# A four-stage layer kernel: operands loaded in an earlier stage, a polynomial with one operation a term, down products moved by a slot

### Which function is being tuned?

```python
x = x + gated_delta(layernorm(x), w_qkv, w_z, w_b, w_a, w_out, conv_w, dt_bias, A_log, norm_weight)
x = x + routed_ffn0(layernorm(x), classifier_w, bias, gate_w, up_w, down_w)
x = x + attention(layernorm(x), w_attn, w_proj)        # 16 heads of 16, causal
x = x + routed_ffn1(layernorm(x), gate_w, w1, w2, w3, sw1, sw2, sw3)

# gates of gated_delta, for 32 heads and 1024 tokens
beta = sigmoid(x @ w_b)
g = -exp(A_log) * softplus(x @ w_a + dt_bias)

# routed_ffn0: 8 routed experts of width 128 and 4 that pass x on; each token takes the
# 2 of 12 with the highest softmax + bias, weights times 1.5
# routed_ffn1: 16 routed experts of width 176, each token takes 2; and a shared expert of width 352
y = sum over the 2 experts e of (silu(t @ w1[e].T) * (t @ w3[e].T)) @ w2[e].T * weight_e
z = (silu(t @ sw1.T) * (t @ sw3.T)) @ sw2.T
```

### What was edited?

The operands of the gates and of the first router are issued in the first norm's block, behind x and the constants. The attention's weights and mask are issued in the first expert layer's block, behind its first two experts. The polynomial takes one `scalar_tensor_tensor` a term where it took a multiply and an add. In the delta rule TensorE and ScalarE wait for fewer of GpSimd's memsets. In the sorted tiles, TensorE's slot runs gate and up of tile t, turn of x of t+1, down of t-2, turn of h of t-1, and VectorE takes y of t-2 ahead of hT of t-1.

```diff
@@ -122,12 +124,17 @@
         block = ctx.enter_context(nc.Block())
 
         if load:
-            x_dram, cst_dram = load
+            x_dram, cst_dram, w_ab_dram, dt_bias_dram, a_log_dram, router_dram, bias_dram = load
 
             @block.sync
             def _(sp):
                 sp.dma_start(k.x[:], x_dram.rearrange("b (c p) d -> p (b c) d", p=P)).then_inc(loaded, 16)
                 sp.dma_start(k.cst[:], cst_dram).then_inc(loaded, 16)
+                sp.dma_start(k.w_ab[:], w_ab_dram.rearrange("(k p) n -> p k n", p=P)).then_inc(k.s_gates, 16)
+                sp.dma_start(k.dtb[:], dt_bias_dram.partition_broadcast(P)).then_inc(k.s_gates, 16)
+                sp.dma_start(k.alog[:], a_log_dram.partition_broadcast(P)).then_inc(k.s_gates, 16)
+                sp.dma_start(k.router0[:], router_dram.rearrange("(k p) e -> p k e", p=P)).then_inc(k.s_router0, 16)
+                sp.dma_start(k.bias0[:], bias_dram.partition_broadcast(P)).then_inc(k.s_router0, 16)
 
         @block.vector
...
-        @block.sync
-        def _(sp):
-            sp.dma_start(w_ab[:], w_ab_dram.rearrange("(k p) n -> p k n", p=P)).then_inc(loaded, 16)
-            sp.dma_start(dtb[:], dt_bias_dram.partition_broadcast(P)).then_inc(loaded, 16)
-            sp.dma_start(alog[:], a_log_dram.partition_broadcast(P)).then_inc(loaded, 16)
-
         @block.tensor
         def _(pe):
-            pe.wait_ge(loaded, 48)
+            pe.wait_ge(k.s_gates, 48)
             for n in range(NT):
                 for kt in range(KT):
...
+            dve.wait_ge(k.s_gates, 48)
             link(dve.tensor_tensor(a[:], ps_ab[:, :, HV:], over(dtb[:], 1, NT), ALU.add))
-            link(dve.tensor_scalar(absa[:], a[:], -1.0, None, ALU.mult))
-            dve.tensor_tensor(absa[:], absa[:], a[:], ALU.max).then_inc(absd, 1)
+            dve.scalar_tensor_tensor(absa[:], a[:], -1.0, a[:], ALU.mult, ALU.max).then_inc(absd, 1)
 
             dve.tensor_scalar(bcl[:], ps_ab[:, :, 0:HV], -80.0, None, ALU.max).then_inc(bneg, 1)
...
@@ -261,11 +261,10 @@
             link(dve.tensor_tensor(s[:], s[:], e[:], ALU.mult))
             link(dve.tensor_tensor(s2[:], s[:], s[:], ALU.mult))
             terms = 9
-            link(dve.tensor_scalar(poly[:], s2[:], 2.0 / (2 * terms + 1), 2.0 / (2 * terms - 1), ALU.mult, ALU.add))
-            for n in range(terms - 2, -1, -1):
-                link(dve.tensor_tensor(poly[:], poly[:], s2[:], ALU.mult))
-                link(dve.tensor_scalar(poly[:], poly[:], 2.0 / (2 * n + 1), None, ALU.add))
-            link(dve.tensor_tensor(poly[:], poly[:], s[:], ALU.mult))
+            link(dve.tensor_scalar(poly[:], s2[:], 2.0 / (2 * terms + 1), None, ALU.mult))
+            for n in range(terms - 1, 0, -1):
+                link(dve.scalar_tensor_tensor(poly[:], poly[:], 2.0 / (2 * n + 1), s2[:], ALU.add, ALU.mult))
+            link(dve.scalar_tensor_tensor(poly[:], poly[:], 2.0, s[:], ALU.add, ALU.mult))
             link(dve.scalar_tensor_tensor(sp_[:], a[:], 0.0, poly[:], ALU.max, ALU.add))
             dve.wait_ge(ea_ready, 1)
...
@@ -710,7 +709,7 @@
 
         @block.scalar
         def _(act):
-            act.wait_ge(s_zero, N_ZERO)
+            act.wait_ge(s_zero, 2)
 
             def conv_r(at, j):
                 q = j % 2
@@ -1061,8 +1060,6 @@
 
         @block.tensor
         def _(pe):
-            pe.wait_ge(s_zero, N_ZERO)
-
             def fill(at, name):
 
                 b, n = on_bank(at, name)
@@ -1145,6 +1142,8 @@
                     pe.wait_ge(s_merged[h], 3 * at.H + l)
                 else:
                     pe.wait_ge(s_Y, 16 * NB * (at.H + 1))
+                    if isinstance(at.H, int):
+                        pe.wait_ge(s_zero, N_ZERO)
                 rows = slice(0, HALF if l else P)
                 for u in range(HU):
...
@@ -1312,6 +1310,7 @@
         def _(sp):
             for s in range(2):
                 sp.dma_start(w[s][:], w_dram[s]).then_inc(s_w[s], 16)
+            ahead(sp)
             with sp.Fori(0, PAIRS - 1) as i:
                 for s in range(2):
                     nxt, done = sp.snap(2 * i + (s + 2)), sp.snap(ND * (2 * i + s + 1))
@@ -1321,7 +1320,7 @@
 
         @block.tensor
         def _(pe):
-            pe.wait_ge(loaded, 16 * (1 + (bias_dram is not None)))
+            pe.wait_ge(k.s_router0, 32)
             for n in range(NT):
                 for kt in range(KT):
...
@@ -1363,9 +1362,6 @@
 
         @block.scalar
         def _(act):
-            act.dma_start(router[:], router_dram.rearrange("(k p) e -> p k e", p=P)).then_inc(loaded, 16)
-            if bias_dram is not None:
-                act.dma_start(bias[:], bias_dram.partition_broadcast(P)).then_inc(loaded, 16)
             act.wait_ge(shifted, 1)
             act.activation(ex[:], lg[:], ACT.Exp).then_inc(exped, 1)
...
@@ -1625,14 +1619,14 @@
             for t in range(1, NTILES + 2):
                 if t < NTILES:
                     who_is[t] = number(t)
+                if t < NTILES:
+                    gate_up(t, who_is[t])
+                if t + 1 < NTILES and routed(t + 1):
+                    turn_x(t + 1)
                 if t >= 2:
                     down(t - 2, who_is[t - 2])
-                if t < NTILES:
-                    gate_up(t, who_is[t])
                 if t <= NTILES:
                     turn_h(t - 1)
-                if t + 1 < NTILES and routed(t + 1):
-                    turn_x(t + 1)
 
         @block.scalar
         def _(act):
@@ -1729,10 +1723,10 @@
             for t in range(NTILES + 2):
                 if t < NTILES:
                     times(t)
+                if t >= 2:
+                    take_y(t - 2)
                 if 0 <= t - 1 < NTILES:
                     take_h(t - 1)
-                if t >= 2:
-                    take_y(t - 2)
             for n in range(NT):
                 if n % GROUP == 0:
...
+class AttnIn:
+
+
+    def __init__(self, k, ctx):
+        nc = k.nc
+        self.w, self.wp, self.mask = (ctx.enter_context(nc.sbuf_tensor(f"at_{n}", shape, F32)) for n, shape in
+                                      (("w", [P, AW_COLS]), ("wp", [P, KT, D]), ("mask", [P, S + 1])))
+        self.s_w, self.s_wp, self.s_mask = (ctx.enter_context(nc.semaphore(f"at_{n}")) for n in ("w", "wp", "mask"))
...
@@ -1861,11 +1863,6 @@
 
         @block.sync
         def _(sp):
-            first = KT * 2 * P
-            sp.dma_start(w[:, 0:first], w_dram[:, 0:first]).then_inc(s_w, 16)
-            sp.dma_start(mask[:], mask_dram).then_inc(s_mask, 16)
-            sp.dma_start(w[:, first:QK_COLS], w_dram[:, first:QK_COLS]).then_inc(s_wr, 16)
-            sp.dma_start(wp[:], wp_dram.rearrange("(k p) n -> p k n", p=P)).then_inc(s_wp, 16)
             sp.dma_start(ex.router[:], router_dram.rearrange("(k p) e -> p k e", p=P)).then_inc(ex.s_router, 16)
             for e in EXPERT_LOADS:
...
@@ -1913,7 +1910,7 @@
             def v(j, _):
                 ps = bank_free("v", j, 0)
                 if j == 0:
-                    pe.wait_ge(s_wv, 16)
+                    pe.wait_ge(s_w, 16)
                 for t in range(2):
                     n = 2 * j + t
                     for kt in range(KT):
@@ -1925,10 +1922,6 @@
             def proj(which, at):
                 Q, b = at
                 ps = bank_free("proj", which, at)
-                if Q:
-                    pe.wait_ge(s_wr, 16)
-                else:
-                    pe.wait_ge(s_w, 16)
                 for kt in range(KT):
                     w0 = wcol(kt, Q, "qk".index(which))
                     mm = pe.matmul(ps[:], w[:, w0:w0 + P], k.xnT[:, kt, b * S:(b + 1) * S], start=(kt == 0),
@@ -2013,8 +2006,6 @@
 
         @block.scalar
         def _(act):
-            act.dma_start(w[:, QK_COLS:], w_dram[:, QK_COLS:]).then_inc(s_wv, 16)
-
             def v_take(j, _):
                 if j == 0:
...
+            with nc.sbuf_tensor("w_ab", [P, KT, 2 * HV], F32) as k.w_ab, nc.sbuf_tensor("dtb", [P, HV], F32) as k.dtb, \
+                    nc.sbuf_tensor("alog", [P, HV], F32) as k.alog:
+                phase_norm(k, "n0", tuple(d[n] for n in ("in_x", "in_cst", "in_w_ab", "in_dt_bias", "in_a_log",
+                                                         "in_router0", "in_router_bias")))
+                phase_gates(k, sc)
+            phase_delta(k, sc, d["in_w_head"], d["in_w_out"], d["in_norm_w"])
+        ain = AttnIn(k, k.ctx)
+
+        def load_attn(sp):
+            sp.dma_start(ain.w[:], d["in_attn"]).then_inc(ain.s_w, 16)
+            sp.dma_start(ain.mask[:], d["in_mask"]).then_inc(ain.s_mask, 16)
+            sp.dma_start(ain.wp[:], d["in_proj"].rearrange("(k p) n -> p k n", p=P)).then_inc(ain.s_wp, 16)
+
+        phase_norm(k, "n1")
+        phase_moe(k, MOE0, d["in_moe0"], load_attn)
+        phase_norm(k, "n2")
+        ex = Experts(k)
+        phase_attn(k, ain, ex, d["in_moe1"], d["in_router1"])
+        phase_norm(k, "n3")
```

(48 more changed lines are left out.)

### Where does the old version spend its time?

How to read it: one execution, slowest core, us unless ns; L and a number is a source line. 1 busy time by engine, 2 the same in 40 slices (tenths; PEclk the granted TensorE clock), 3 DMA queues, 4 the chain that set the end, 5 groups by cost and what they waited for, 6 DMA issues and landing times. The chain is left out here.

```text
span 1901.3 us, 31207 instructions
## 1 busy us (share of the span) xinstructions
PE 1685.1 (89%) x9564; PEld 1236.2 (65%) x9564; DVE 1175.4 (62%) x2691; ACT 904.9 (48%) x2397; POOL 604.7 (32%) x877
## 2 busy tenths in 40 slices
PE   2689999989999998999999999998689799977775
PEld 2367778777786776877778677787555455554553
DVE  4568677676876867768687686874444354523223
ACT  0555756647566575665756557561211133421110
POOL 0514434354342543425434254340200112213003
PEclk7899999999999999999999999996889877877998
DMA  1110010110101001010010101100011440003112
GB/s 34 41 37 14 26 39 7 33 21 21 38 7 34 15 25 40 7 33 16 25 38 7 34 13 26 22 7 10 1 34 33 185 177 1 1 1 125 42 37 80
DMA packets 121043, 65.96 MB, mean 35 GB/s; under 512 B 91424, under 2 KB 111776, under 8 KB 120864
## 3 DMA queue, kind: packets, MB, share of 16 engines
q1 hardware_dynamic: 118768, 59.28, 11.0%
q0 software_dynamic: 1536, 4.20, 0.7%
q10 hardware_dynamic: 560, 0.28, 0.1%
HBM read 46.16 MB, written 17.56 MB: 34 GB/s over the span
## 5 line engine op out<-in xcount | busy, mean ns | idle before, releaser
L857 DVE SCALAR_TENSOR_TENSOR dr_acc<-dr_raw,dr_wh,dr_acc 128x512 f32<-128x512 f32 x384 | 306.6, 812 | 64.7 <-ACT dr_acc L722 62.0
L1078 PE MATMUL dr_pp<-xnT,dr_wh 128*128 128x512 f32 x512 | 251.6, 626 | 22.2 <-issue 15.7
L1078 PEld LDWEIGHTS dr_pp<-xnT,dr_wh 128*128 128x128 f32 x512 | 95.8, 200 | 112.4 <-issue 96.5
L681 POOL TENSOR_TENSOR dr_dT<-dr_dT,cst 128x512 f32<-128x512 f32 x64 | 88.4, 1381 | 239.2 <-DVE dr_dT L891 239.2
L667 POOL TENSOR_TENSOR dr_gm<-cst,dr_hs 128x512 f32<-128x512 f32 x64 | 77.7, 1224 | 258.6 <-PE dr_pG L1118 133.2
L1151 PEld LDWEIGHTS dr_pI<-dr_Y,dr_nl 128*64 128x64 f32 (+1 forms) x1536 | 130.9, 161 | 33.8 <-issue 26.6
L1166 PEld LDWEIGHTS dr_pI<-dr_V,dr_X 128*64 128x64 f32 (+1 forms) x1536 | 130.0, 160 | 28.8 <-issue 23.7
L1151 PE MATMUL dr_pI<-dr_Y,dr_nl 128*64 128x64 f32 (+1 forms) x1536 | 139.9, 247 | 4.7 <-DMA dr_Y<-dr_blocks_y 3.0
L1166 PE MATMUL dr_pI<-dr_V,dr_X 128*64 128x64 f32 (+1 forms) x1536 | 139.6, 247 | 1.0 <-DVE dr_V L981 0.8
L721 ACT ACTIVATE dr_raw<-dr_pp 128x512 f32<-128x512 f32 x128 | 76.3, 596 | 132.5 <-PE dr_pp L1078 123.8
L1110 PE MATMUL dr_pp<-dr_wh,xnT 128*128 128x256 f32 x512 | 122.8, 383 | 14.6 <-ACT dr_acc L722 14.6
(11 more groups left out here) (262 smaller groups left out, 3752.6 us busy)
## 6 DMA issues: line engine op xcount, KB each, us to landing
dr_wh<-in_w_head SPq DMA_DIRECT2D x16, 776.0 KB, 4.7
ex_w<-in_moe SPq DMA_DIRECT2D x18, 608.0 KB, 15.7
dr_wo<-in_w_out SPq DMA_DIRECT2D x16, 256.0 KB, 4.8
dr_sorted_x<-ex_zero SPq DMA_DIRECT2D x1, 3968.0 KB, 27.4
dr_sorted_y<-so_xt SPq DMA_DIRECT2D x31, 128.0 KB, 1.7
m_w<-in_moe SPq DMA_DIRECT2D x8, 384.0 KB, 3.1
so_xt<-dr_sorted_x SPq DMA_DIRECT2D x3, 1024.0 KB, 10.2
dr_blocks_l<-dr_nl SPq DMA_DIRECT2D x128, 16.0 KB, 1.7
```

The source lines that it names most:

```text
L681: pool.tensor_tensor(d, d, over(k.c(C_LE), 1, U), ALU.mult).then_inc(s_am, 1)
L857: dve.scalar_tensor_tensor(acc[q][:], raw[q][:, w:w + S], wh[at.ps][:, col:col + 1], acc[q][:], ALU.mult, ALU.add).then_inc(done[q], 1)
L1078: mm = pe.matmul(flat(ps), wh[at.ps][:, w0:w0 + P], k.xnT[:, kt, b * S:(b + 1) * S], start=(kt == 0), stop=(kt == KT - 1))
```

### How fast was the old version?

| what | value |
|---|---|
| time, median of 3 runs | 1908.45 us (1907.8 to 1911.01) |
| profiled execution, its time and its span | 1903.04 us, 1901.3 us |
| TensorE busy | 1685.1 us, 89% |
| VectorE busy | 1175.4 us, 62% |
| norm, gates, and the first matmul of the delta rule | begins at 0, at 19.1, at 52.85 us |
| the polynomial of the gates on VectorE | 35.53 to 42.59 us, 18 operations |
| first expert layer begins | 1381.9 us |
| attention begins | 1497.8 us |
| memset of va on GpSimd, which the first reads of V wait for | 1499.02 to 1502.90 us |
| 47 tiles of the second expert layer | 1725.4 to 1891.2 us |
| chain of waits there, shared tile at full clock | down product 1.13, gate and up 1.20, silu 0.33, copy of hT 0.43; one every 3.43 us |
| fetch of the first sorted tile issued, its transpose on TensorE | 1745.95, 1749.96 us |
| scatters of the sorted rows on GpSimd | 16, from 1724.31 to 1744.49 us |

### Faster or slower?

The edit saved 2.9% of the run time.

| | before | after |
|---|---|---|
| time, median | 1909.49 us (1907.8 to 1911.01) | 1852.74 us (1851.33 to 1855.24) |
| ratio, 95% interval | 1 | 0.9705 (0.9681 to 0.9729) |
| profiled execution: time, span | 1903.04, 1901.3 us | 1855.24, 1853.4 us |

The kernel became 56.75 us faster, against a forecast of 46 us. The kernel before was timed again beside the experiments, at 1908.34 and 1908.14 us, and each of them is compared with the median taken beside it. It cuts every trace at the same six events. `gates` has only the new gates, `order` only the new order of the sorted tiles, `TensorE` only that engine's half of it, and `rest` is all of the change but the order. Each column is one profiled execution. All values are us.

The account below looks back on a forecast made before the run. Stages run one after another, so shortening a stage's head shortens the span; TensorE's own work bounds a sorted tile. 4.5 + 2.9 + 4.8 + 2.7 + 23 + 2 + 6 = 46 us, so 1862 us, range 1851 to 1879.

Parts of the forecast that it names:

- The ring and its cut: Sorted tiles: TensorE idles 0.76 us before each down product, waiting through hT, h, gate and up; the new order cuts this.
- The size of a routed tile: Sorted tiles: TensorE's own work bounds a tile at 2.75 to 2.8 us, from 3.51; 31 routed tiles give 23 us.
- The stall at the expert number's read: Sorted tiles: the read could stall TensorE every tile, clock 1.2 GHz, tile about 5 us, kernel about 1935; slower given 0.02.
- The first sorted row: First shared tiles give only 2 us: scatters end at 1744.5 and the first sorted rows come at about 1748.
- The tail: Kernel's end: the 16 gathers, 1.25 us apart, now end after the tiles, leaving 6 of 8.6 us or more.
- The gates: Stage ahead of the delta rule: earlier loads give 4.5 us, shorter polynomial 2.6 and absolute value 0.3.
- The first router: Router of the first expert layer: it waited for its bias, and 4.8 us of that goes.
- The attention: Attention's head: matmuls can begin 3.9 us earlier, but V waits for the memset of va, so 2.7 us.
- the delta rule, which had no term: Delta rule: it still waits for its own weights, so its fewer waits give almost nothing.

### Why was the prediction right, and where it was too small?

The range of 1851 to 1879 us held the measured 1852.74 us, 1.7 us above its lower end. The forecast was 1862 us. The main cause of the gain is the place of the down product in TensorE's order. Before, it stood ahead of the next tile's gate and up products and waited there. With it behind them, and nothing else changed but the places of the two transposes beside it on the same engine, the kernel fell from 1908.34 to 1871.74 us and a routed tile from 3.51 to 2.49 us. In the kernel with all the rest of the change, the order on both engines is worth 38.8 us (1891.56 to 1852.74).

- **The ring and its cut: right.** Before, TensorE stood idle 0.76 us in each routed tile: down product, gate and up, silu, h, copy to hT, and only then the next down product. The traces show 3.51 us a tile with the old order and 2.49 us with the new. The Trainium skill, page "TensorE: Matmul & The Clock Gate", section "Part 2: What happens when you issue a matmul", says that matmuls stay in program order and only weight loads are pulled ahead. By that rule gate and up can't pass a down product that waits, and the traces agree. VectorE's own half of the edit, which takes the copy of y ahead of the copy to hT, did nothing useful. Without TensorE's half it made the tile 3.84 us and the kernel 1923.98 us, in one execution, and beside TensorE's half it changed 111.69 us from the first scatter to the first gather to 111.59.
- **The size of a routed tile: mis-sized.** It was put at 2.75 to 2.8 us, from the busy time before with its drain of the pipeline, and something for the read of the expert number ahead of the gate and up products. It is 2.49 us, the bare sum of the spacings between the starts of TensorE's matmuls. The gate and up products show a busy time of 1.35 us, but the next matmul starts 1.19 us after them. The read of the expert number leaves no gap where a down product and a transpose are queued ahead of it. Over 31 tiles the term was 23 us and measured 31.3 us (118.87 to 87.62). This is most of the shortfall.
- **The stall at the expert number's read, named as what could go wrong: did not happen.** With no gap and granted clock 0.97 in that stretch there was no tile of 5 us. Its time, given as about 1935 us, comes to 1931 us when 31 tiles of 5 us take the place of those of 2.775 us in the forecast.
- **The first sorted row: right.** The chain of GpSimd's 16 scatters bounds it, so the eight shared tiles ahead of it could give little. Counted from the first scatter, the row came 1.93 us earlier (25.65 to 23.72), where 2 were said. What was not said: TensorE reached it early and stood idle 7.93 us, its granted clock fell to 0.50, and the next down product took 1.91 us where later ones take 1.03.
- **The tail: right.** It gave 6.0 us, from 32.47 to 26.45. TensorE's last down product now ends at 1842.1 us, and the last of the 16 gathers is issued at 1845.73.
- **The gates: right in the stage.** It gave 7.2 us at the end of the stage, where 7.4 were said. The polynomial went from 7.06 us to 4.4. But the term was counted in full, as if what follows could not answer. With only the earlier loads and the shorter arithmetic of the gates the kernel took 0.9962 (0.995 to 0.9975) of the time before, 5.2 us less. Its delta rule took 1328.21 us, against 1326.20 to 1326.92 us in three kernels with unchanged gates and 1323.20 us in the profiled execution of before. It took 1332 us in the kernel after and in the one with all of the change but the order.
- **The first router: mis-sized.** 4.8 us were said, and the stretch from the norm ahead of it to the attention shrank by 7.1. The wait for the bias gave 4.8. Of the rest, 1.9 us is that the router's 32 matmuls took 5.12 us instead of 7.00, at a granted clock of 0.71 instead of 0.50, with an idle of 0.94 us ahead of them instead of 5.75. With only the gates' part of the change, which keeps a wait of 5.55 us there, they took 7.00 us.
- **The attention: mis-sized.** 2.7 us were said. By the start of its first projection the stage is 4.3 us ahead, for V's first 16 products now run beside the memset of va, in 3.69 us at 2.4 GHz. Before, all 32 took 9.74 us, from 1501.83 us on, at a granted clock of 0.73. The whole stretch, to the first scatter, is 222.8 us in the two kernels with the early load, 226.48 us in the profiled execution of before, and 230.2 to 230.7 us in four other kernels that load as before, at granted clocks of 0.79, 0.78 and 0.76. So it gave 3.6 to 7.8 us. What goes beyond the 4.3 us at the head lies late in the stage, where the clock is granted longer. The execution of before has that too, without the early load, so that this part is the change's is not shown.
- **The profiled execution of before lies below all its timed ones**, at 1903.04 us against 1907.8 to 1911.01. Its delta rule was 3 us and its attention 4 us shorter than in the kernels that leave them untouched. So the difference of the two traces, 47.9 us, understates the measured 56.75 us.

Summed with the sizes that the other kernels' traces give, 46 + 8.3 (tiles) + 2.3 (router) + 4.9 (attention, of which 1.6 is at its head) - 5.5 (delta rule, 1332.2 against 1326.7) - 0.2 (gates) is 55.8 us, beside 56.75 measured. Two misses nearly cancel: the attention's stretch gave 4.9 us more than its term, and the delta rule, which had no term, took 5.5 us back. That they cancel is luck. Without the second alone the time would have been about 1847 us, an estimate from this sum, and below the range. The parts timed by themselves add less well. The order alone on both engines gave 33.5 us and all but the order 16.8 us, 50.3 together, and the 6 us that are missing have no cause shown. What makes the delta rule of the two kernels with all the other edits 1332 us, rather than the 1328 us with the gates' part alone, is open: a spread between executions and the fewer waits for memsets were not told apart.

### What carries over to other kernels?

In a software pipeline, look at what stands first in each slot of an engine that keeps its order. If that instruction waits for another engine, everything behind it waits too, and here that included the gate and up products, from which the next one's operand is made. Move it behind the work that is ready, and the loop falls to that engine's own work. Size that work by the spacing of the starts of its matmuls, not by their busy time. Before adding up the gains at the heads of stages, ask for three or more executions of the untouched stages: here one trace was off by 7 us, more than several of the terms.

### What did the runs show of the hardware?

- An earlier start changes at which point TensorE's clock rises. Twelve identical matmuls after an identical wait took 7.14 us in a kernel with the old gates and 8.13 us in one whose gates ended 7 us sooner. Their starts were 0.85 us apart before the rise and 0.43 us after it. The Trainium skill, page "TensorE: Matmul & The Clock Gate", section "Part 1: The HAM clock gate", says that the gate follows how busy the array has been and does not restart with the kernel. That the rise comes at another matmul when the work ahead of it shifts agrees with the first half; no run here shows the second.
- Even the same head can fall on either side: the 32 matmuls of the gates took 7.06 us in the kernel after and 5.19 us in the kernel with all but the order, which has the same program up to there.
- The granted clock column is not to be trusted at a trace's start. It reads 1.00 from 19.41 to 40.37 us of the kernel after and 0.55 in the same stage of before, while the 32 matmuls took 7.06 and 7.09 us. It also reads 1.00 over the twelve matmuls of 8.13 us. The durations tell the level.
- Reading the expert number from SBUF directly ahead of a tile's gate and up products left no gap on TensorE at a spacing of 2.49 us.
